# Graph attention with edge masks: TensorE issues the turn of a head's maximum ahead of the row tile beside it

### Which function is being tuned?

```python
msg = h_neigh[None, :, :] + E[edge_types]
q = (h_target @ Wq.T + bq).reshape(Bt, H, DH)
k = (msg @ Wk.T + bk).reshape(Bt, Bn, H, DH)
v = (msg @ Wv.T + bv).reshape(Bt, Bn, H, DH)
scores = jnp.einsum('bhd,bnhd->bhn', q, k) / np.sqrt(DH)
mask = adjacency[:, None, :] == 0
scores = jnp.where(mask, -1e9, scores)
attn = jax.nn.softmax(scores, axis=-1)
attn = jnp.where(mask, 0.0, attn)
out = jnp.einsum('bhn,bnhd->bhd', attn, v).reshape(Bt, d)
return layernorm(x + out @ Wo.T + bo)
```

### Which lines change?

In the loop over column tiles, at the last tile of each head, `turn_max` of the next head is issued ahead of row tile `s + 7` where it was issued behind it. The ramp ahead of the loop, with the first head's turn, stays as it is.

```diff
             for s in range(n_tiles):
+                if s % CHUNKS == CHUNKS - 1 and s + 1 < n_tiles:
+                    turn_max((s + 1) // CHUNKS)
                 if s + LEAD - 1 < n_tiles:
                     row_tile(s + LEAD - 1)
-                if s % CHUNKS == CHUNKS - 1 and s + 1 < n_tiles:
-                    turn_max((s + 1) // CHUNKS)
                 col_tile(s)
```

### What did one profiled run look like?

One profiled execution on the slowest core, in us unless ns is written; L12 is line 12 of the kernel. 1 busy time (PEld: TensorE's weight loads), 2 busy tenths in 40 slices (PEclk: granted clock), 3 DMA queues, 4 the chain that ended last, 5 costly groups with the idle time before them and its releaser, 6 DMA issues.

```text
span 58.0 us, 886 instructions
## 1 busy us (share of the span) xinstructions
PE 48.6 (84%) x284; PEld 19.9 (34%) x287; DVE 39.9 (69%) x109; ACT 31.0 (53%) x55; POOL 28.7 (49%) x27
## 2 busy tenths in 40 slices
PE   1999999999229799999999999989999999889000
PEld 0340577544012143332323233322133455468000
DVE  2008399927009999999999997498999960176640
ACT  4300440400840037698989898859858993523600
POOL 2999504790000000839898989895895990000000
PEclk9999999999999999999999999999999999999999
DMA  0794799999999500000000000000000000000033
GB/s 0 173 391 113 272 374 410 347 245 230 228 232 210 122 1 0 0 0 0 6 11 0 0 0 0 0 0 0 0 0 0 0 11 0 0 0 0 0 87 94
DMA packets 3973, 5.16 MB, mean 89 GB/s; under 512 B 337, under 2 KB 2514, under 8 KB 3970
## 3 DMA queue, kind: packets, MB, share of 16 engines
q1 hardware_dynamic: 3714, 4.39, 27.4%
q0 software_dynamic: 256, 0.72, 4.8%
HBM read 3.28 MB, written 0.26 MB: 61 GB/s over the span
## 4 chain that ended last, share of the span: by engine, by line
PE 50%; DVE 17%; DMA 15%; ACT 7%; issue 5%; SPq 1%; DVEq 1%; ACTq 0%
PE col_ps L346 12%; DMA stacks<-parts 10%; PE row_ps L321 8%; PE mix_ps L371 7%; DMA k_in<-k_pack 6%; PE row_ps L371 6%; DVE masked L566 6%; PE misc_ps L331 5%; PE col_ps L349 5%; ACT stacks L463 4%; PE row_ps L300 3%; DVE msg_t L508 2%; DVE stats L586 2%; DVE neg_max L558 2%; DVE k_rest L519 1%
## 5 line engine op out<-in xcount | busy, mean ns | idle before, releaser
L281 POOL TENSOR_TENSOR probs<-probs,edges_cols 128x512 int32<-128x512 int32 x14 | 18.4, 1317 | 14.5 <-ACT probs L470 13.6
L566 DVE CUSTOM_DVE_ANT_0 masked<-row_ps,bias_rows 128x512 bf16<-128x512 f32 x32 | 20.5, 688 | 4.4 <-PE row_ps L321 4.3
L470 ACT ACTIVATE probs<-col_ps 128x512 f32<-128x512 f32 x32 | 17.0, 602 | 1.5 <-PE col_ps L349 0.8
L321 PE MATMUL row_ps<-stacks 96*128 96x512 bf16 x32 | 12.2, 381 | 2.2 <-DMA stacks<-parts 2.1
L346 PE MATMUL col_ps<-stacks 98*128 98x512 bf16 x32 | 12.2, 385 | 0.6
L463 ACT CAST stacks<-misc_ps 2x512 bf16<-2x512 f32 x8 | 4.6, 577 | 7.1 <-PE misc_ps L331 7.1
L293 PE MATMUL misc_ps<-idle 128*128 128x512 bf16 x26 | 7.2, 437 | 1.2 <-DVE idle L504 1.2
L346 PEld LDWEIGHTS col_ps<-stacks 98*128 98x128 bf16 x32 | 3.1, 96 | 8.8 <-ACT probs L470 3.7
L321 PEld LDWEIGHTS row_ps<-stacks 96*128 96x128 bf16 x32 | 3.1, 98 | 7.6 <-DVE neg_max L566 3.2
L217 POOL DMA_DIRECT2D stacks<-parts x4 | 3.2, 832 | 2.9 <-ACT parts L450 1.8
L576 DVE SCALAR_TENSOR_TENSOR probs<-probs,edges_cols 128x512 f32<-128x512 f32 x4 | 4.6, 1218 | 0.0
(11 more groups left out here) (75 smaller groups left out, 52.4 us busy)
## 6 DMA issues: line engine op xcount, KB each, us to landing
adj_rows<-adj SPq DMA_DIRECT2D x1, 1024.0 KB, 7.9
adj_cols<-adj_t SPq DMA_DIRECT2D x1, 1024.0 KB, 10.9
stacks<-parts SPq DMA_DIRECT2D x8, 128.0 KB, 5.5
stacks<-parts POOLq DMA_DIRECT2D x4, 128.0 KB, 6.0
k_in<-k_pack SPq DMA_DIRECT2D x1, 321.5 KB, 3.3
q_in<-q_pack SPq DMA_DIRECT2D x1, 320.5 KB, 3.0
x_rows<-x SPq DMA_DIRECT2D x1, 256.0 KB, 6.0
out<-normed SPq DMA_DIRECT2D x2, 128.0 KB, 1.8
```

What stands on the lines that cost most here:

```text
L281: nc.gpsimd.tensor_tensor(words, words, edges_cols[:, c, :], ALU.mult).then_inc(edges_kept_by_pool, 1)
L321: nc.tensor.matmul(row_ps[:, i % ROW_BANKS, :], queries[0:SCORE_ROWS, h, t * PARTS:(t + 1) * PARTS], keys[0:SCORE_ROWS, h, :], start=True, ...
L470: nc.scalar.activation(probs[:, h, c, :], col_ps[:, s % COL_BANKS, :], ACT.Exp, scale=SCORE_SCALE).then_inc(exps_done, 1)
L566: nc.vector.tensor_tensor_reduce(out=masked[:, i % MASKED_SLOTS, :], in0=row_ps[:, i % ROW_BANKS, :], in1=bias_rows[:, t, :], scale=-1.0, ...
```

### How long did it take before?

| | |
|---|---|
| median of 3 runs | 59.56 us (59.08 to 61.16) |
| the profiled execution: time, span | 59.82 us, 58.0 us |
| PE busy | 48.6 us (84% of the span) |
| DVE busy | 39.9 us (69%) |
| ACT busy | 31.0 us (53%) |
| POOL busy | 28.7 us (49%) |
| chain that ended last, by engine | PE 50%, DVE 17%, DMA 15%, ACT 7%, issue 5% |
| granted TensorE clock, mean | 0.999 |

### What was expected?

The chain through TensorE bounds heads 1 to 5, but GpSimd and VectorE would collide: last cut 2.3 us late, less 0.2 to 0.3 slack, about +2.0 on 59.56. Predicted 61.5 us, range 60.3 to 62.0.

### Did it help?

Run time went up by 4.6%.

| times in us | before | after |
|---|---|---|
| median | 59.75 us (59.08 to 61.16, 4 runs) | 62.41 us (61.93 to 62.95, 4 runs) |
| profiled execution: time, span | 59.82, 58.0 us | 62.95, 61.1 us |
| first row tile starts | 16.98 | 17.68 |
| turn 0 starts | 20.30 | 21.00 |
| turn 7 starts | 42.26 | 45.39 |

The kernel became slower: ratio 1.0458, 95% interval 1.0295 to 1.0622. The ratio leaves out executions that took over 1.5% more than the fastest of their kernel. The spans differ by 3.1 us. The first row tile started 0.70 us later in the profiled execution, ahead of anything that was changed. The stretch from turn 0 to turn 7 grew by 2.43 us, and everything behind it took the same time.

The account below looks back on a forecast made before the run.

Parts of the forecast that it names:

- the cut of head 2 would fall behind GpSimd's start: VectorE's cut in head 2: with the turn 0.22 us earlier, GpSimd starts near 25.31 and the cut ends near 26.6.
- its sum: Loss over heads 2 to 7: 26.6 plus five intervals of 3.54 puts the last cut at 44.3 instead of 42.04.
- the loop, once caught, stays caught: Loop after the first held cut: each next cut waits for GpSimd's operation to end, cut ends 3.54 us apart.
- The gain: Whole kernel if the cut stays ahead of GpSimd in every head: about 0.65 us gained, 58.9 us; faster by over 2%: 0.06.
- Its first term: Heads 1 to 5: a 0.22 us row matmul leaves the chain between column tile and turn; five turns give 1.1 us back.
- 0.22 us at the first mix: Ahead of the first mix: 0.22 us of the gain returns as cost.
- 0.22 at turn 6: At turn 6, where the row tile used to hide in a wait: 0.22 us of the gain returns as cost.
- the last term of the sum: Ahead of turn 7: 0.2 to 0.3 us of the last cut's 2.3 us delay is slack, leaving about +2.0.
- its reckoning of the gain: Case without collision: 1.1 us back over five turns, less 0.22 before the first mix and 0.22 at turn 6, about 0.65.
- the sum for the loss: Case with collision: last cut 2.3 us late, less 0.2 to 0.3 slack ahead of turn 7, about +2.0 on 59.56.

### Why was the prediction right in its cause and too small in its size?

The prediction was 61.5 us, with a range of 60.3 to 62.0; the measured median is 62.41 us, outside it. The main cause of the slowdown is a collision between GpSimd's masks and VectorE's small subtraction on the maxima (the cut), which the earlier turn brings about. All stretches below are from turn 0 to turn 7: a turn is the group of four matmuls that turns a head's maximum into rows, heads and turns count from 0, and each stretch is from one profiled execution. In the profile after the change the cuts of heads 2 to 5 take 1.06 to 1.14 us instead of 0.17 to 0.28, each ending 0.02 to 0.03 us behind the mask that holds it, and a head takes 3.53 us instead of 2.92.

- The prediction said that the cut of head 2 would fall behind GpSimd's start. It did, by 0.15 us (26.15 against 26.00), where before the change it had been 0.08 us ahead. With the turn of head 1 alone moved, the stretch grew by 2.23 us of the full change's 2.43, from 21.96 us. The prediction took one mask of GpSimd for 1.34 us, half of a row of two; one lasts 1.27, which changes its sum by less than 0.1.
- It said that the loop, once caught, stays caught at 3.54 us a head. The cuts' ends stand 3.53 or 3.54 us apart from head 2 to head 7. With no turn moved and the cut of head 2 held back by a 128x512 copy on VectorE, so that it came 0.26 us behind GpSimd's start, the stretch took 24.39 us, the same as with the change. With a 128x128 copy, which left the cut 0.14 us ahead, it took 22.11.
- It said that without the collision the change would gain. With GpSimd made to wait for the cut the stretch took 21.13 us, and with GpSimd's masks reduced to 16 columns 20.81, both under the 21.96 of the kernel before. In both traces TensorE's clock was low in the ramp, which by itself helps the cut to come first; for the added wait no run separates the two. The gain had been put at 0.65 us and was 0.83 and 1.15. Its first term, 1.1 us over five heads, came out at 1.09 with the short masks. The prediction then charged 0.22 us at the first mix (the matmuls of the values ahead of turn 6) and 0.22 at turn 6, but left out that the kernel before already lost 0.5 us to a held cut ahead of turn 6 (0.68 us instead of 0.17): from turn 5 to turn 6 it took 3.53 us, and 3.26 with the short masks.
- The step that failed is the last term of the sum, "0.2 to 0.3 of that is slack ahead of turn 7": taken off as slack, where 0.21 us came on top. The sum took the last cut as what turn 7 waits for, found it 2.3 us late, and counted off the slack that this cut had before. But turn 7 waits for TensorE's own queue, in both kernels: PE is busy for all of the window between turns 6 and 7. That window grew from 3.71 to 3.92 us, since the row tile that had been issued ahead of turn 6 now lies in it; with this row tile alone put back it was 3.70 again. The right sum starts at turn 6, 2.22 us late (20.47 us behind turn 0 instead of 18.25), and adds 0.21, which is the 2.43 measured. The prediction had named this 0.22 us, but only in its reckoning of the gain, and left it out of the sum for the loss. So it had +2.0 instead of +2.43, though its 2.3 us for the last cut was close to the 2.21 measured.
- On 59.56 us, the median it started from, +2.43 gives 62.0. The remaining 0.4 us up to 62.41 is not accounted for by the changed stretch, and its cause stays open. The median of the kernel before itself became 59.75 with one more run, and in the profiled execution of the kernel after, ahead of anything changed, the first row tile started 0.70 us later. What makes that start vary was not tried.

The Trainium skill, page "SBUF — State Buffer", section "SBUF: two separate sides", says that VectorE and GpSimd share a pair of SBUF ports under an exclusive lock, taken by a VectorE operation with two SBUF inputs against a GpSimd operation that reads SBUF, and that the one that comes second is blocked for the whole of the other's instruction. This trace agrees: the cut has two SBUF inputs, and its length is set by what is left of the mask (asked 0.15 us behind the start it takes 1.14 us, 0.83 us behind it 0.47).

### What carries over to other kernels?

Where two engines run in one loop and one can lock the other out, look at who comes first and by how much, before anything in the loop is made faster: here a margin of 0.08 us decided over 2.4 us. With a wait that fixes the order (GpSimd behind the cut) the same change took 21.13 us from turn 0 to turn 7 instead of 24.39, though in an execution whose ramp at a lower clock may have had a part in it. And when work is moved behind a waiting instruction, carry its cost to the next stretch in which the engine is full, in the losing branch of the sum as in the winning one.

### What did the runs show of the hardware that was not expected?

- A held instruction is shown busy, not idle: the cuts of 1.06 us have no idle time in front of them, and VectorE's busy time rose by 2.6 us with the same 109 instructions (the eight cuts from 2.6 to 5.6 us). A longer mean of an unchanged instruction is the sign.
- VectorE's row masks (L566), which take one input from PSUM and one from SBUF, are not held: they take 0.68 to 0.69 us with GpSimd's mask running beside them or not.
- VectorE's own masks of 128x512 (L576, both inputs in SBUF) took 1.22 us on average in the kernel before, beside GpSimd's full masks; with the short ones they took 0.68 to 0.73 us. GpSimd's mask beside them took up to 1.61 us instead of 1.27.
- In four of the eight profiled executions TensorE's granted clock fell to about 0.50, which is 1.2 GHz instead of 2.4, in the ramp of row tiles. In the run with the 128x128 copy the engine had been idle 3.62 us waiting for a DMA (`stacks<-parts`), then started at full clock and fell to half of it about 1 us later. Its matmuls then took 0.63 us instead of 0.38. With the 128x512 copy the clock fell after 2.69 us of idle time, while in the kernel after 3.12 us of idle time, ended at 17.68, were followed by a ramp at full clock: like idle times had unlike outcomes. From 24 to 50 us the clock was 1.00 in all eight.
